# An eight-stage token pipeline: z1's evacuation ahead of xn, statistics first in a step, and a changed prologue

## The edit

On ScalarE z1's evacuation moves ahead of xn and ahead of Q's exponentials; K's exponentials move from the end of the step before to the start of the step; an Exp of one column, whose result is unused, stands ahead of `z3_in`. On VectorE the statistics of tile s+2 come first, key times value after the query sum, the second scan behind the first bias, and the division ahead of the mean of the FFN's inner row. On GpSimd the addition of b2 moves from early in the step to ahead of its last product. On TensorE the spread of the denominators moves ahead of V's remaining chunks. In the prologue half of W2 is loaded by the sync queue behind the other weights and half behind the first h; the second tables reach to pair 8\*TP instead of 4\*TP, and the third ones are left out, so the late ones shrink from PAIRS-6\*TP to PAIRS-8\*TP.

```diff
-        LATE = (PAIRS - 6 * TP)
+        LATE = (PAIRS - 8 * TP)
...
+        exp_unused = col(72)
...
+            def load_w2(d0, d1):
+                sp.dma_start(w2_raw.rearrange("p (d f) -> p d f", d=DC)[:, d0:d1],
+                             w2.rearrange("(d p) f -> p d f", p=P)[:, d0:d1]).then_inc(w2_in, 16)
+            load_w2(0, 2)
...
             load_h(0, 0)
+            load_w2(2, 4)
             step(-2, 0, True)
...
# GpSimd, step
+                if more:
+                    if is_static(s) and s == 2:
+                        pool.wait_ge(tables_ready, 1)
+                    powers(s + POOL_LEAD, 1 - half, 0)
+                if has(s, 1):
+                    numerator(s + 1)
+                if more:
+                    powers(s + POOL_LEAD, 1 - half, 1)
+                if has(s, 0):
+                    rstd(s, ve3, ve3_ready, rstd3, rstd3_ready)
+                if more:
+                    coefs(s + POOL_LEAD, 1 - half, 0)
+                if has(s, 1):
+                    deviation2(s + 1)
                 if has(s, 0):
...
                     nc.gpsimd.tensor_tensor(h1[:, half, :], h1[:, half, :], b2_bc, ADD).then_inc(h1b_ready, 1)
                 if more:
-                    if is_static(s) and s == 1:
-                        pool.wait_ge(tables_ready, 2)
-                    powers(s + POOL_LEAD, 1 - half, 0)
-                if has(s, 1):
-                    numerator(s + 1)
-                if more:
-                    powers(s + POOL_LEAD, 1 - half, 1)
-                if has(s, 0):
-                    rstd(s, ve3, ve3_ready, rstd3, rstd3_ready)
-                if has(s, 1):
-                    deviation2(s + 1)
-                if more:
-                    coefs(s + POOL_LEAD, 1 - half, 0)
                     coefs(s + POOL_LEAD, 1 - half, 1)
...
# ScalarE, step
                 if has(s, 1):
-                    exps(s + 1, (1,))
+                    exps(s + 1, (0,))
                 if has(s, -1):
                     z3_out(s - 1, 1)
+                if has(s, 0):
+                    z1_out(s)
+                if has(s, 1):
+                    exps(s + 1, (1,))
                 if has(s, 2):
                     norm1_apply(s + 2, half)
-                if has(s, 0):
-                    z1_out(s)
...
                 if has(s, 0):
                     gelu(s, 0)
+                if has(s, 1):
+                    den_out(s + 1)
                 if has(s, 1) and has(s, 2):
                     carry(s + 1)
                 if has(s, 0):
                     gelu(s, 1)
-                if has(s, 1):
-                    den_out(s + 1)
-                if has(s, 0):
                     square3_of(s)
+                    nc.scalar.activation(exp_unused, eps, ACT.Exp)
                     z3_in(s)
-                if has(s, 2):
-                    exps(s + 2, (0,))
                 if has(s, 1):
                     norm2_apply(s + 1, 1 - half)
...
# VectorE, step
+                if has(s, 2):
+                    norm1(s + 2, half)
                 if has(s, 1):
                     key_map(s + 1)
                     running_sum(s + 1, 1)
-                    key_value(s + 1)
-                if has(s, 2):
-                    norm1(s + 2, half)
-                if has(s, 1):
-                    running_sum(s + 1, 0)
                     query_map(s + 1)
                     query_sum(s + 1)
+                    key_value(s + 1)
                 if has(s, 0):
                     bias1(s, 0)
+                if has(s, 1):
+                    running_sum(s + 1, 0)
+                    invert(s + 1)
+                if has(s, 0):
                     bias1(s, 1)
-                if has(s, 1):
-                    invert(s + 1)
                 if has(s, -1):
                     residual2(s - 1, 1 - half)
+                if has(s, 1):
+                    divide(s + 1)
                 if has(s, 0):
                     mean3(s)
                     norm3(s)
-                if has(s, 1):
-                    divide(s + 1)
-                if has(s, 0):
                     affine3(s)
...
# VectorE, prologue
-            tables(2 * TP, 4 * TP, second_tables)
+            ternary(0, 1)
+            tables(2 * TP, 8 * TP, second_tables)
...
-            tables(4 * TP, 6 * TP, tables_ready)
             divide(0)
...
-            tables(6 * TP, PAIRS, tables_ready, late_squares, 6 * TP, late_work)
+            tables(8 * TP, PAIRS, tables_ready, late_squares, 8 * TP, late_work)
             all_steps(dve, step)
...
# TensorE, step
+                if has(s, 1):
+                    spread(s + 1)
                 if has(s, 2):
                     project(s + 2, "v", range(1, DC))
                 if has(s, 1):
-                    spread(s + 1)
-                if has(s, 2):
-                    project(s + 2, "k", range(0, 2))
-                if has(s, 1):
                     output_product(s + 1)
                 if has(s, 2):
-                    project(s + 2, "k", range(2, DC))
+                    project(s + 2, "k")
                     project(s + 2, "q", range(0, 2))
```

More of the change, by code:

```diff
@@ L462, in step @@
                     rstd(s, ve3, ve3_ready, rstd3, rstd3_ready)
+                if more:
+                    coefs(s + POOL_LEAD, 1 - half, 0)
                 if has(s, 1):
                     deviation2(s + 1)
+                if has(s, 0):
+                    pool.wait_ge(xc_ready, s + 1)
+                    if is_static(s):
+                        pool.wait_ge(b2_in, 16)
+                    nc.gpsimd.tensor_tensor(h1[:, half, :], h1[:, half, :], b2_bc, ADD).then_inc(h1b_ready, 1)
                 if more:
-                    coefs(s + POOL_LEAD, 1 - half, 0)
                     coefs(s + POOL_LEAD, 1 - half, 1)
@@ L489, in _ @@
             coefs(3, 1, 1)
-            pool.wait_ge(tables_ready, 1)
             powers(4, 0, 0)
@@ L507, in w_sum @@
                 raw, sem_in, unused = ((w1_raw, w1_in, abs_out1), (w2_raw, w2_in, abs_out2))[i]
-                if j == 0:
-                    act.wait_ge(sem_in, 16)
+                if j == 0 or (i == 1 and j == 2):
+                    act.wait_ge(sem_in, 16 + 8 * j * i)
                 if i or j:
@@ L653, in _ @@
                 w_sum(0, j)
-            act.wait_ge(wqkv_in, 16)
-            act.dma_start(w2_raw.rearrange("p (d f) -> p d f", d=DC),
-                          w2.rearrange("(d p) f -> p d f", p=P)).then_inc(w2_in, 16)
             for j in range(3):
@@ L660, in _ @@
             w_rescale(0, 3)
[L661 to L664, removed]
             w_sum(1, 0)
             w_sum(1, 1)
+            norm1_apply(0, 0)
+            xT_out(0)
+            w_evacuate(0, 0)
+            w_evacuate(0, 1)
+            w_sum(1, 2)
+            w_sum(1, 3)
             exps(0, (0,))
@@ L669, in _ @@
             w_evacuate(0, 3)
-            w_sum(1, 2)
             exps(0, (1,))
-            w_sum(1, 3)
             rows_out(1)
@@ L680, in _ @@
             xT_out(1)
-            nc.scalar.activation(late_squares, squares[:, :, :, 6 * TP:PAIRS], ACT.Copy).then_inc(squares_out, 1)
-            for j in range(3):
+            nc.scalar.activation(late_squares, squares[:, :, :, 8 * TP:PAIRS], ACT.Copy).then_inc(squares_out, 1)
+            for j in range(4):
                 w_rescale(1, j)
             norm2_apply(0, 0)
-            w_rescale(1, 3)
-            act.wait_ge(tables_ready, 1)
             w_evacuate(1, 0)
@@ L689, in _ @@
             spread_vector(b1_bc, b1, FF, bc_in)
-            exps(1, (0,))
             w_evacuate(1, 2)
@@ L969, in step @@
                     running_sum(s + 1, 1)
+                    query_map(s + 1)
+                    query_sum(s + 1)
                     key_value(s + 1)
-                if has(s, 2):
-                    norm1(s + 2, half)
+                if has(s, 0):
+                    bias1(s, 0)
                 if has(s, 1):
                     running_sum(s + 1, 0)
-                    query_map(s + 1)
-                    query_sum(s + 1)
+                    invert(s + 1)
                 if has(s, 0):
-                    bias1(s, 0)
                     bias1(s, 1)
-                if has(s, 1):
-                    invert(s + 1)
                 if has(s, -1):
                     residual2(s - 1, 1 - half)
+                if has(s, 1):
+                    divide(s + 1)
                 if has(s, 0):
@@ L1011, in _ @@
             link(V.memset(kx_first, 0.0))
-            ternary(0, 1)
+            scale_of(1)
             key_map(0)
@@ L1021, in _ @@
             running_sum(0, 0)
-            scale_of(1)
+            norm1(1, 1)
             invert(0)
-            norm1(1, 1)
-            tables(4 * TP, 6 * TP, tables_ready)
             divide(0)
-            for j in range(3):
+            for j in range(4):
                 ternary(1, j)
@@ L1030, in _ @@
             norm2(0, 0)
-            ternary(1, 3)
             scale1(0)
```

(6 more changed lines are left out.)

## The computation

```python
h = state_space_rows(log_dt, B, A, x)          # 8 x 256 x 512: powers of dA times coefficients
h = concatenate([h, txt], axis=1)              # 8 x 333 x 512
z = layernorm(h)
q, k, v = split(z @ w_qkv); q, k = elu(q) + 1, elu(k) + 1
kv, ks = decay_scan(k * v), decay_scan(k)      # along the 333 tokens
h = h + (q * kv / clip(head_sum(q * ks), 1e-6)) @ w_out
z = layernorm(h)
g = gelu(bitlinear(z, w1, b1))                 # 512 -> 2048; activations to 8 bits by row, weights ternary
h = h + bitlinear(layernorm(g) * gamma + beta, w2, b2)
```

## The kernel as it stood

| | before |
|---|---|
| median of three runs | 846.58 us (845.9 to 848.14) |
| profiled execution, its span | 848.34 us, 846.6 us |
| TensorE busy | 617.5 us (73%) |
| VectorE busy | 538.6 us (64%) |
| ScalarE busy | 408.0 us (48%) |
| GpSimd busy | 353.9 us (42%) |
| chain that ended last, by engine | DVE 28%, PE 18%, issue 15%, ACT 11%, POOL 10% |
| chain, the largest line | PE L1171 (first FFN product) 11% |

### One profiled run, no edit

One profiled execution on the slowest core, in us unless ns is written; L12 is line 12 of the kernel. 1 busy time (PEld: TensorE's weight loads), 2 busy tenths in 40 slices (PEclk: granted clock), 3 DMA queues, 4 the chain that ended last, 5 costly groups with the idle time before them and its releaser, 6 DMA issues.

```text
span 846.6 us, 12929 instructions
## 1 busy us (share of the span) xinstructions
PE 617.5 (73%) x4760; PEld 457.0 (54%) x4800; DVE 538.6 (64%) x811; ACT 408.0 (48%) x521; POOL 353.9 (42%) x381
## 2 busy tenths in 40 slices
PE   2238573968879779797797797976976969769653
PEld 1237372746657457475584565754745746548321
DVE  6977786557556666476566764755657647556843
ACT  1735562444456444554464445544644455345442
POOL 0256494675483764945747546022022020220110
PEclk8559695989889899898998998988989889889896
DMA  7920050001110101001000011010000000000000
GB/s 248 411 86 26 2 188 12 14 12 26 26 26 26 22 15 29 21 25 25 25 25 14 23 26 27 26 26 14 26 2 24 13 12 25 12 12 14 13 3 19
DMA packets 29538, 34.28 MB, mean 40 GB/s; under 512 B 18004, under 2 KB 19412, under 8 KB 28604
## 3 DMA queue, kind: packets, MB, share of 16 engines
q1 hardware_dynamic: 28396, 26.17, 10.7%
q10 hardware_dynamic: 1104, 7.60, 2.4%
HBM read 24.07 MB, written 10.96 MB: 41 GB/s over the span
## 4 chain that ended last, share of the span: by engine, by line
DVE 28%; PE 18%; issue 15%; ACT 11%; POOL 10%; POOLq 0%; ACTq 0%; DVEq 0%
PE bank_pair L1171 11%; DVE arena L944 6%; DVE small L948 5%; DVE arena L937 5%; ACT arena L594 3%; DVE arena L926 3%; POOL small L424 3%; POOL small L413 2%; PE bank L1143 2%; PE bank_qk L1181 2%; POOL small L419 2%; ACT arena L587 1%; ACT arena L569 1%; ACT L555 1%; PE bank L1041 1%
## 5 line engine op out<-in xcount | busy, mean ns | idle before, releaser
L1171 PE MATMUL bank_pair<-w1T,arena 128*128 128x512 bf16 x317 | 108.8, 493 | 121.5 <-ACT arena L587 118.7
L1143 PE MATMUL bank_qk<-xT,wqkv_sb 128*128 128x128 f32 x1344 | 164.5, 279 | 0.8 <-ACT xT L546 0.8
L1143 PEld LDWEIGHTS bank_qk<-xT,wqkv_sb 128*128 128x128 f32 x1344 | 159.5, 195 | 10.3 <-issue 10.2
L926 DVE SCALAR_TENSOR_TENSOR arena<-bank_pair,small,arena 128x1024 f32<-128x1024 f32 x42 | 53.9, 1284 | 168.6 <-PE bank_pair L1171 168.6
L1171 PEld LDWEIGHTS bank_pair<-w1T,arena 128*128 128x128 bf16 x336 | 37.7, 118 | 178.7 <-issue 108.9
L413 POOL TENSOR_TENSOR small<-small 128x1 f32<-128x1 f32 x42 | 25.2, 600 | 229.6 <-DVE small L906 148.1
L594 ACT ACTIVATE arena<-arena,small 128x1024 f32<-128x1024 f32 x42 | 49.9, 1234 | 126.5 <-DVE small L955 126.5
L424 POOL TENSOR_TENSOR small<-small 128x1 f32<-128x1 f32 x63 | 34.6, 549 | 176.7 <-DVE small L939 173.4
L1157 PE MATMUL bank<-w2T,arena 128*128 128x512 bf16 x315 | 80.9, 390 | 18.5 <-ACT arena L580 17.9
L1198 PE MATMUL bank<-wout_sb,arena 128*128 128x512 f32 x168 | 82.9, 639 | 13.8 <-DVE arena L896 13.0
L1143 PE MATMUL bank<-xT,wqkv_sb 128*128 128x128 f32 x672 | 84.3, 280 | 0.0
(11 more groups left out here) (159 smaller groups left out, 1173.2 us busy)
## 6 DMA issues: line engine op xcount, KB each, us to landing
h_sb<-token_rows SPq DMA_DIRECT2D x21, 256.0 KB
out_dram<-arena SPq DMA_DIRECT2D x20, 256.0 KB
arena<-in_L_ffn_w_dram SPq DMA_DIRECT2D x1, 4096.0 KB, 17.9
arena<-in_L_ffn_w_dram ACTq DMA_DIRECT2D x1, 4096.0 KB, 16.7
token_rows<-kst SPq DMA_DIRECT2D x16, 256.0 KB, 2.6
wqkv_sb<-in_L_attn_w_qkv_dram SPq DMA_DIRECT2D x1, 3072.0 KB, 25.0
token_rows<-in_txt_dram SPq DMA_DIRECT2D x1, 1232.0 KB
w1T<-in_x_dram SPq DMA_DIRECT2D x1, 1024.0 KB, 5.5
```

Of the source, the lines that this page charges most:

```text
L926: V.scalar_tensor_tensor(g_ff[:, part], pair[:, :], r1, b1_bc[:, part], MULT, ADD).then_inc(gpre_ready, 1)
L1143: ins = nc.tensor.matmul(bank[:, f * P:(f + 1) * P], wqkv_sb[:, k, w0 + f * P:w0 + (f + 1) * P], xT[:, k, :], start=(k == 0), stop=(k == D ...
L1171: ins = nc.tensor.matmul(ps_f[j % 2][:, :], xqT[:, k, :], w1T[:, k, 512 * j:512 * j + 512], start=(k == 0), stop=(k == DC - 1))
```

## Forecast, written ahead of the run

It took the steady part as bound by a loop through four engines, not one engine's work. Five us in each of 19 steps made 95 us, plus 6 us ahead of the steps, giving 745 us, range 727 to 775.

## Measured

Run time went down by 16.3%.

The changed kernel takes 709.30 us (median of four runs, 708.07 to 709.74) against 847.33 us of the kernel before (median of four, 845.9 to 848.14): a ratio of 0.837, with a 95% interval of 0.8353 to 0.8387. Its profiled execution spans 706.3 us.

The account below looks back on a forecast made before the run.

Parts of the forecast that it names:

- the two moves that it priced: ScalarE and VectorE: z1's evacuation ahead of xn and statistics first let the first FFN product follow z1's transpose by about one evacuation.
- That leaves some 4.6 us: TensorE's hole before the first FFN product: of 5.98 us, 0.7 kept by the evacuation, 0.7 given back by the division.
- the 5 us predicted: Gain per step, some 4.6 us from the hole and 0.4 from the Exp table load, in 19 steps: 95 us.
- The danger named for the other side: xn behind GpSimd's late product and K's early Exp hold transposes and sums; step grows 1 us, about 866 us; slower 0.03.
- A step no shorter than about 28 us: TensorE as next limit: its 27.88 us busy time bounds a step at about 28; a 29 us step was taken.
- the late tables are a fifth smaller: Prologue: first product waits 17.77 us behind xn during VectorE's late tables; evacuation no longer waits, tables shrink; 6 us gained.
- The division, counted as 0.7 us lost of each step: VectorE: the division now stands ahead of the mean, giving back 0.7 us of the 5.98 us hole.
- The Exp table load, 0.4 us: ScalarE: the 1.28 us load delaying the next xc moves under the wait for the scale; TensorE's order hides most; 0.4 us.

## Review

### Why the prediction was wrong

The direction and the place of the hole were right, the size was not: 745 us (727 to 775) was predicted, 709.3 measured, and 101 us of gain were expected where 138 came. Two steps of the sum failed. It took the hole as closed by the two moves that it priced, z1's evacuation and the statistics, which together gave 44 us; and it took TensorE's busy time in one step with rows of the state-space part, 28 us, as the floor of all steps, where the later ones now take 25.3 us.

**The main cause of the outcome** is that the change takes one hole out of the queues of three engines, ScalarE, VectorE and GpSimd. Before, TensorE stood idle for 5.98 us of a 34.1 us step, waiting for z1's evacuation, which stood behind xn on ScalarE, which waited for statistics. With z1's evacuation moved ahead alone, the kernel took 815.93 us, and TensorE stopped later in the step, 3.45 us for xn's transpose. With the statistics first as well it took 801.98 us, and the stop was still between the halves of the first FFN product. Only with the query sum ahead of key times value and of the second scan on VectorE, the first bias ahead of that scan, one of GpSimd's two groups of coefficient products ahead of the deviation that the FFN's input is normalized by, and the addition of b2 behind that, did it fall to 736.03 us: the second bias then came 6.88 us after the product's start and no longer 11.0 to 12.7. With z1's evacuation alone put back behind xn the finished kernel took 745.00 us, 35.7 us more. The remaining orders of the step brought it to 718.54 us, the prologue to 709.30. So 44 us of the 138 come from the two moves that the prediction priced, and 66 (some 2.5 us uncertain, as these runs were on two chips) from orders that it did not price. Which part of the 66 is VectorE's and which GpSimd's was not run apart.

**"That leaves some 4.6 us" of the 5.98 us.** This step of the prediction took the hole as closed once z1's evacuation and the statistics had moved, less what the evacuation and the division would cost. For these two moves that is refuted: z1's evacuation ahead shortened the path from the scale of the FFN's inner row to the first product from 16.06 to 10.15 us and lengthened the next path, to the second bias, from 7.31 to 12.83. The whole change gains 5.86 us in a step with rows (58.6 us over ten), near the 5 us predicted, but partly by luck: it took orders that the sum did not hold.

**The danger named for the other side did not bite.** The prediction feared that GpSimd's product at the end of its step would hold xn, and K's exponentials at the start of the step the transposes. In the kernel before, two groups of coefficient products in a row stood ahead of the deviation that xn needs; in the changed one b2's addition and one group do, and the other group runs earlier. With GpSimd's old order and both moves, that deviation waited for GpSimd's own product, and xn started 3.64 us after the first FFN product; with the new orders of VectorE and GpSimd, 1.31 us. In the changed kernel the deviation again stands behind GpSimd's product (the statistics are ready at 354.21 us, it starts at 356.16), but xn starts 0.84 us after the first FFN product, whose eight matmuls take 1.90 us, so TensorE does not stop for it.

**"A step no shorter than about 28 us" for all 19 steps.** The 27.88 us of TensorE were read from a step with rows and with slow matmuls. They held 2.08 us of row matmuls, which the late steps have not, and 1.37 us lost in the first product (3.27 us for eight matmuls against 1.90). The row matmuls of that step:

```profile
408.43 2.08 PE L1119 MATMUL bank<-low,high 64*64 64x64 f32 x64
```

Without both, 24.4 us are left; in a late step of the changed kernel TensorE is busy 24.72 us of 25.29. Seven steps therefore gained 58.2 us where 35 were counted. This is the largest single error, 23 us. The notion that TensorE is the next limit was right; its floor was taken from the wrong steps. The rest of the sum, in profiled spans: the prologue with the first step gave 21.5 us where 11 were counted, the ten steps with rows 58.6 where 50 were, the last of the nineteen steps with the tail 2.0 where 5 were.

**The prologue: "the late tables are a fifth smaller", 6 us.** With the prologue put back alone the kernel took 718.54 us, so it is worth 9.2 us, but not for that reason. The 17.77 us that the first product of all waited are another matter: with z1's evacuation moved ahead alone that product ran at 123.40 us instead of 141.15, and the first product of the next step at 173.27 instead of 179.07; with the statistics first as well, that came at 170.25. So 8.8 us of the 21.5 come from the two moves and 11.5 from the prologue (157.58 against 169.09). As to its tables, the late ones took 20.4 us before (112.81 to 133.17) and 21.0 us after (99.65 to 120.64). Rows of each kernel, before first, then after:

```profile
127.38 1.15 DVE L784 TENSOR_TENSOR arena<-tab,arena 128x960 f32<-128x960 f32 x1
128.56 1.16 DVE L785 TENSOR_TENSOR tab<-arena 128x960 f32<-128x960 f32 x1
```

```profile
112.21 2.02 DVE L785 TENSOR_TENSOR arena<-tab,arena 128x768 f32<-128x768 f32 x1
114.26 1.71 DVE L786 TENSOR_TENSOR tab<-arena 128x768 f32<-128x768 f32 x1
...
119.68 0.96 DVE L789 TENSOR_TENSOR tab<-arena 128x768 f32<-128x768 f32 x1
```

The pieces are a fifth smaller, yet take 1.7 to 2.0 us instead of 1.15, while GpSimd works at the same time; before, it had stopped at 126.44. After it stops in the changed kernel, at 118.83, the same operation takes 0.96 us. What gained is that they began 13.2 us sooner: the middle tables, 10.3 us ahead of the division (85.32 to 95.64), had been merged into the earlier ones (which grew from 9.4 to 13.4 us), and the first h's statistics began at 49.51 instead of 54.19 us. Which part W2's earlier load has in this was not run alone.

**The division, counted as 0.7 us lost of each step.** This loss does not show. In steps without rows the path from the second bias to the scale is 10.72 us before and after. The trace shows why: ahead of the mean the division takes the place of the inversion of the denominators, which moved ahead of the second bias, so that the mean still starts when the GELU is done, 2.50 us after the second bias in both kernels; and where the division lay before, VectorE would have waited for GpSimd's power for the standard deviation. The kernel before, with the power (0.55 us) starting at 432.41 us:

```profile
432.28 0.69 DVE L896 TENSOR_TENSOR arena<-attn_work,bank_qk 128x512 f32<-128x512 f32 x1
...
432.99 2.35 DVE L944 SCALAR_TENSOR_TENSOR arena<-arena,small 128x2048 f32<-128x2048 f32 x1
```

In steps with rows that path grows by 1.74 us, but by as much in the run that kept the old division: GpSimd's power stands behind a product, so that the operation that needs it starts 0.94 us later after the second bias (6.76 against 5.82 us), and that operation itself takes 3.15 us instead of 2.35.

**The Exp table load, 0.4 us.** Together with K's exponentials, the denominators, the spread and the division it was worth 17.5 us, about 1 us a step, between the runs of 736.03 and 718.54 us (on two chips, so some 2.5 us uncertain). The term was too small: before, the load and K's exponentials stood ahead of the normalization of z1's input, which started 4.90 us after the scale; now it starts 3.25 us after it, and the path from the scale to the first product is 1.63 us shorter in steps without rows and 0.41 us in steps with rows. The load itself was not run apart from the exponentials. The trace shows 1.28 us for it in both kernels; the Trainium skill, "ScalarE activation tables: per-element evaluation and per-set limits", section "What a function is on this engine", puts functions of different sets one load of 1283 ns apart, and the traces agree. The order decides only which wait it lies under: now ScalarE's wait for the scale.

### What to carry to other kernels

When an operation is moved out of a hole in a pipeline of queues, follow the freed engine to its next wait before counting the hole as gained: here the wait moved to the other half of the same product until the queues of two other engines, VectorE and GpSimd, were put in the order in which the results are needed. Read the floor of the next limit from the stage it is to hold for, at the granted clock it will then have: a busy time taken from a step with holes holds both the slow matmuls and the work that other steps lack. And undo one move from the finished state as well as making it alone; the two numbers, here 35.7 and 30.2 us, show whether moves help each other or do the same work twice.

### What the runs showed of the hardware

The clock's share was larger than expected. TensorE idled 5.98 us before the first product, and its eight matmuls then took 3.27 us, 3.59 in other steps; with the hole closed they take 1.90. The granted clock of the ten steps with rows went from 0.91 to 1.00, the full level of 2.4 GHz throughout. A hole of 5 to 6 us thus cost its own length here and 1.4 to 1.7 us in the eight matmuls after it. With z1's evacuation put back behind xn, a hole of 2.92 us was followed by eight matmuls in 1.90 us (granted clock 1.00) in one step and in 3.22 us (0.58) in the next, so a hole of that size cost more than its length in some steps only.

VectorE and GpSimd slow each other in the steps with rows. The same VectorE operation, once beside GpSimd's products and once in a step without rows, with the products on either side of its start, and the second of them as it ran a step earlier:

```profile
352.91 1.25 POOL L409 TENSOR_TENSOR kprod<-coef,tab 128x512 f32 x1
...
370.14 1.06 POOL L408 TENSOR_TENSOR kprod<-coef,tab 128x512 f32 x1
370.20 3.15 DVE L945 SCALAR_TENSOR_TENSOR arena<-arena,small 128x2048 f32<-128x2048 f32 x1 [1.60 <-POOL small L431]
...
371.17 3.11 POOL L409 TENSOR_TENSOR kprod<-coef,tab 128x512 f32 x1
```

```profile
505.73 2.35 DVE L945 SCALAR_TENSOR_TENSOR arena<-arena,small 128x2048 f32<-128x2048 f32 x1 [0.66 <-POOL small L431]
```

VectorE's operation takes 0.80 us longer, and GpSimd's product 3.11 us where it took 1.25 us at 352.91. The Trainium skill, "SBUF — State Buffer", section "Who interferes with whom", says that a VectorE operation with two inputs in SBUF contends with a GpSimd operation that reads SBUF, and calls the port pair that they share an exclusive lock. The trace fits that: a product was still running for 1.00 us when VectorE's operation began at 370.20, and that operation took 0.80 us longer; the next product started at 371.17 and ended at 374.28, 0.93 us after VectorE's operation ended at 373.35. A denser schedule raises the price of this: in ten steps that operation took 31.48 us together instead of 23.52 before.
